# A small transformer tower on one core: start, shift of the middle maximum, expert schedule and last sums rearranged

## Chip, cores, metric

One core of one Trainium2 chip. The time is the device time of one execution in microseconds (us). TensorE multiplies matrices, VectorE, ScalarE and GpSimd (POOL in the rows) work elementwise, SyncE (SP) issues most transfers. PE is TensorE's matmul, PEld its weight load, DVE is VectorE and ACT is ScalarE.

## What is computed

32 images are cut into 16 patches each; with a class token that is 17 tokens of width 64 per image, 544 tokens in all. Four blocks follow, each added to the running value h:

```python
h = tokens(x) @ W.T + b; h = concat([cls_tok, h], axis=1)      # (32, 17, 64)
# layer 0 attention: keys softmaxed over tokens, lam = sm^T value, batch norm of lam
h = h + query @ batchnorm(einsum('bnd,bne->bde', softmax(key, axis=1), value))
# layer 0 ffn: 8 heads, 64 slices
sw  = softmax((x_mid @ W_slice + b_slice) / temp)              # tokens to slices
tok = einsum('bhnc,bhng->bhgc', fx_mid, sw) / (sw.sum(2)[..., None] + 1e-5)
att = softmax(q(tok) @ k(tok).T * SCALE)                       # slice attention
h = h + einsum('bhgc,bhng->bhnc', att @ v(tok), sw) @ W_out + b_out
# layer 1 attention: causal, relu, no softmax
h = h + (relu(mask(q @ k.T)) / row_counts) @ v @ Wo.T
# layer 1 ffn: 16 experts, the best two of each token
h = h + sum_e dispatch[..., e] * ((silu(x @ w1[e]) * (x @ w2[e])) @ w3[e])
```

Each block but the first reads the layer norm of h.

## The kernel before

The engines' programs are written out by hand, one block for each engine, with semaphores between them; the order in a block is the order in which the engine runs. Every matmul is recorded under the helper line 1188 (transposes 1195, shifts 1192).

**Start.** The pixels arrive in three channels of two halves; from each channel two chunks of 128 pixels per patch are made. `reorder` copies a chunk into an order in which TensorE can transpose it (ScalarE the even chunks, VectorE the odd ones), TensorE transposes it into PSUM, the same engine copies it out (`placed`), and TensorE multiplies it with the turned token weights into bank 3 (22 records per chunk). Ahead of this loop (lines 1296 to 1312) TensorE waits for the identity, runs fills (`keep_clock`, products whose result nobody reads), turns the token weights, waits for a small load, writes the bias rows into bank 3 and runs three more fills.

**Layer 0 and its folds.** While the attention of layer 0 runs, TensorE also multiplies weights together: `fold_logits` (line 1249) makes the slice logits' weights, `fold_second`, `fold_out` others. `k_sm` marks the softmaxed keys, which TensorE turns next (line 1347). VectorE reads the folded logits at line 934, after it has scaled q (line 893).

**Slice attention (lines 1567 to 1600, and the same loop on VectorE and ScalarE).** Six tiles of six images, NT = 6; the last has two. A tile has three pairs of images, p = 0, 1, 2 (the last tile one). Iteration i = 2 to 6 makes the slices of tile i - 1 and the attention of tile i - 2. Per pair: TensorE computes `logits` into banks 5 and 6, VectorE takes the maximum (line 1032), TensorE subtracts it (`attention_shift`, two products with a negated identity), ScalarE takes the exponential into `fe` (line 544), VectorE sums it and takes the reciprocal (1038, 1040), and GpSimd scales `etx` with it (764). The next pair's logits wait for the exponential, since they use the same banks. `norms(t)` (lines 990 to 1009) is a chain of four small steps on VectorE: sum, add 1e-5 (line 1001), reciprocal, product into `snT`; TensorE turns `snT` (`slices`), ScalarE copies it as blocks into `etx`. `r(t)` multiplies `fe` and `etx`, `products_back` follows, and VectorE masks its result into `pT` (line 1017). GpSimd meanwhile splits the expert weights in two parts (lines 743, 748).

**Layer norms.** `layernorm(k)` on TensorE runs `NORM_FILL[k]` fills, waits for the normalized tokens xn and turns them.

**Experts (lines 1683 to 1706).** Sixteen experts in eight pairs j; a pair has four units (an expert, half the tokens): two products each for w1 and w2 (`up`), SiLU on ScalarE (618), product on VectorE (1118), then `down(j - 1)`. The gate's weights per token are turned (`dispatch_turned`, after pair GATED), copied to `dispT`, and spread over the rows of a pair by a product (`dispatch(d)`, into bank 5, d = 0 to 15). VectorE multiplies a pair's output by it (`weighted(d)`, line 1166) into one of four shares, and GpSimd adds shares 0 to 13 into `total`. At the end TensorE sums the two experts in `total` and in the last two shares with `twin` (two stacked identities) in tiles of 51 tokens, and VectorE adds h and stores into xn (line 1180). SyncE stores two pieces, ScalarE one.

## Time and profile before

| what | us |
|---|---|
| median of 3 runs | 181.06 (180.54 to 183.86) |
| the profiled execution | 181.18 |
| its span, first to last instruction | 179.4 |
| busy: TensorE matmul, VectorE, ScalarE, GpSimd | 152.6, 110.5, 85.8, 69.0 |
| start until the last token product | 0 to 20 |
| layer 0 attention and folds | 20 to 46 |
| slice attention | 46 to 124 |
| layer 1 attention | 124 to 136 |
| experts, last sums | 136 to 173 |
| store until the end | 173.6 to 179.4 |

Busy times overlap, and a busy TensorE is not one at its peak. A row's "idle before" says how long the engine had stood still and who released it. The granted clock (PEclk) is a share of TensorE's full clock.

### The profile page before, as it was taken

The numbers are of one execution on the slowest core, as the hardware profiler recorded it, in microseconds if no ns is written. First come the engines' busy times: TensorE is split into PE (matmuls) and PEld (weight loads), VectorE is DVE, ScalarE is ACT, GpSimd is POOL, SyncE is SP. The second block draws the span as 40 slices with busy tenths as digits, with TensorE's granted clock in tenths as the row PEclk, the third lists the DMA queues.
The fourth block names the chain that finished last, engine by engine and source line by source line (L and its number), as shares of the span: only waits on it lengthen the run. The fifth ranks groups of instructions, "written<-read, shape, count | busy, mean of one in ns | idle before, by whom it ended". The sixth has DMA issues, their size and how long they took to land.

```text
span 179.4 us, 5796 instructions
## 1 busy us (share of the span) xinstructions
PE 152.6 (85%) x2392; PEld 122.8 (68%) x2392; DVE 110.5 (62%) x297; ACT 85.8 (48%) x199; POOL 69.0 (38%) x145
## 2 busy tenths in 40 slices
PE   6699989987978665999898979999898799999840
PEld 5398968876746453886775868888697677778430
DVE  3122557389786869839868694746265984757620
ACT  0423173422557693745776665571424555446400
POOL 7772007404675629354494553120000001544510
PEclk9999999699999999569999999999969999999998
DMA  4931124992000000000000000000000000000001
GB/s 134 242 77 23 21 53 109 216 220 52 5 0 0 0 4 4 4 0 4 4 4 0 4 5 4 4 5 4 0 4 0 0 0 0 5 0 0 0 5 30
DMA packets 9797, 5.58 MB, mean 31 GB/s; under 512 B 5098, under 2 KB 9194, under 8 KB 9772
## 3 DMA queue, kind: packets, MB, share of 16 engines
q1 hardware_dynamic: 9270, 4.37, 12.2%
q10 hardware_dynamic: 502, 0.85, 1.9%
q8 instruction: 19, 0.31, 0.7%
q14 instruction: 6, 0.05, 0.1%
HBM read 5.08 MB, written 0.14 MB: 29 GB/s over the span
## 4 chain that ended last, share of the span: by engine, by line
PE 45%; DVE 25%; ACT 8%; issue 8%; POOL 6%; DMA 2%; ACTq 1%; POOLq 1%; DVEq 0%
PE bank L1188 38%; POOL total L793 6%; PE bank L1195 5%; DVE usum L1038 3%; DVE nsum L1001 2%; DMA rowbias<-in_L_tok_b_dram 2%; DVE umax L1032 2%; PE bank L1192 2%; ACT etx L375 2%; DVE snT L1008 1%; DVE pT L1017 1%; DVE nsum L999 1%; DVE region L1118 1%; ACT sexp L491 1%; ACT fe L544 1%
## 5 line engine op out<-in xcount | busy, mean ns | idle before, releaser
L793 POOL TENSOR_TENSOR total<-total,fe 128x272 f32<-128x272 f32 x14 | 10.7, 766 | 41.7 <-DVE fe L1166 41.7
L1188 PE MATMUL bank<-ident 128*128 128x128 f32 x102 | 17.7, 331 | 2.3 <-POOL ident L662 1.6
L1188 PEld LDWEIGHTS bank<-ident 128*128 128x128 f32 x102 | 15.4, 234 | 4.4 <-issue 2.4
L618 ACT ACTIVATE region<-bank 128x272 f32<-128x272 f32 x32 | 12.6, 405 | 11.7 <-PE bank L1188 10.1
L764 POOL TENSOR_TENSOR etx<-etx,urec 128x272 f32<-128x272 f32 x16 | 10.4, 650 | 17.1 <-DVE urec L1040 17.1
L1118 DVE TENSOR_TENSOR region<-region,bank 128x272 f32<-128x272 f32 x32 | 13.3, 436 | 5.2 <-ACT region L618 3.6
L524 ACT ACTIVATE region<-bank,imgmask 128x512 f32<-128x512 f32 (+1 forms) x17 | 11.6, 686 | 5.4 <-PE bank L1188 5.3
L375 ACT ACTIVATE region<-bank 128x272 f32<-128x272 f32 (+1 forms) x19 | 8.3, 434 | 10.2 <-PE bank L1195 7.8
L1188 PE MATMUL bank<-sn,region 64*64 64x64 f32 x512 | 12.0, 229 | 1.2 <-ACT fe L544 1.1
L1188 PEld LDWEIGHTS bank<-sn,region 64*64 64x64 f32 x512 | 10.0, 139 | 4.4 <-issue 2.8
L1032 DVE TENSOR_REDUCE umax<-bank 128x8 fp32r<-128x512 f32 x16 | 10.7, 669 | 3.5 <-PE bank L1188 3.4
L1038 DVE TENSOR_REDUCE usum<-fe 128x8 f32<-128x512 f32 x16 | 10.8, 673 | 2.9 <-ACT fe L544 2.9
L544 ACT ACTIVATE fe<-bank 128x512 f32<-128x512 f32 x16 | 9.4, 593 | 5.3 <-PE bank L1192 5.3
L1188 PE MATMUL bank<-xS,w1h 128*128 128x272 f32 x32 | 10.0, 313 | 1.1 <-DVE region L1118 0.9
L754 POOL TENSOR_TENSOR sw<-sexp,srec 128x512 f32<-128x512 f32 x6 | 6.3, 1043 | 11.2 <-DVE srec L988 11.2
L375 ACT ACTIVATE etx<-bank 64x204 f32<-64x204 f32 (+1 forms) x24 | 7.6, 317 | 6.0 <-DVE snT L1008 5.5
L1188 PE MATMUL bank<-etx,fe 128*64 128x34 f32 x256 | 9.8, 239 | 0.6 <-ACT etx L375 0.4
L1192 PE MATMUL bank<-umax,negid 128*128 128x256 f32 x32 | 7.9, 334 | 2.5 <-DVE umax L1032 2.5
L1188 PEld LDWEIGHTS bank<-etx,fe 128*64 128x64 f32 x256 | 9.2, 154 | 1.4 <-ACT etx L375 0.6
L387 ACT ACT_TABLE_LOAD x6 | 7.7, 1283 | 4.3 <-issue 4.2
L1166 DVE TENSOR_TENSOR fe<-region,bank 128x272 f32<-128x272 f32 x16 | 6.8, 435 | 4.8 <-issue 2.3
L1188 PE MATMUL bank<-xS,w2h 128*128 128x272 f32 x32 | 9.2, 288 | 0.0
(258 smaller groups left out, 377.0 us busy)
## 6 DMA issues: line engine op xcount, KB each, us to landing
w<-in_L_ffn_w_dram SPq DMA_DIRECT2D x5, 512.0 KB, 8.1
region<-in_x_dram ACTq DMA_DIRECT2D x3, 256.0 KB, 7.1
region<-in_x_dram SPq DMA_DIRECT2D x3, 256.0 KB, 6.0
region<-in_L_tok_W_dram SPq DMA_DIRECT2D x1, 192.0 KB, 3.4
wfx_a<-in_L_ffn_W_fx_dram SPq DMA_DIRECT2D x1, 128.0 KB
wx_a<-in_L_ffn_W_x_dram SPq DMA_DIRECT2D x1, 128.0 KB
wout<-in_L_ffn_W_out_dram SPq DMA_DIRECT2D x1, 128.0 KB, 2.3
out_dram<-xn SPq DMA_DIRECT2D x1, 63.8 KB
```

Source lines behind the costliest of these rows:

```text
L375: return nc.scalar.activation(dst, src, ACT.Copy)
L524: nc.scalar.activation(zx[0:q, t % 2, p, :], bank[7][0:q, :], ACT.Copy, scale=imgmask[0:q, p:p + 1]).then_inc(s["z_sb"], 1)
L544: nc.scalar.activation(by_parity(fe[:, t % 2, p]), both_parities(t), ACT.Exp).then_inc(s["u_exp"], 1)
L618: nc.scalar.activation(silu[:, n % SILUS, :], bank[2 * n % RING][:, 0:HALF], ACT.Silu).then_inc(s["e_silu"], 1)
L764: nc.gpsimd.tensor_tensor(mine, mine, urec[:, t % 2, p, :].unsqueeze(2).unsqueeze(3).to_broadcast([128, H, 2, N]), ALU.mult).then_inc(s["u ...
L793: nc.gpsimd.tensor_tensor(mine, mine, share[:, d % SHARES, :], ALU.add).then_inc(s["e_acc"], 1)
L1032: nc.vector.tensor_reduce(umax[:, t, p, :].rearrange("p (k q) -> p k q", q=2), both_parities(t), AX_X, ALU.max).then_inc(s["u_max"], 1)
L1038: nc.vector.tensor_reduce(usum[:, t % 2, p, :], fe[:, t % 2, p], AX_X, ALU.add).then_inc(s["u_sum"], 1)
L1118: nc.vector.tensor_tensor(hid[:, n % HIDS, :], silu[:, n % SILUS, :], bank[(2 * n + 1) % RING][:, 0:HALF], ALU.mult).then_inc(s["e_hid"], 1)
L1188: return nc.tensor.matmul(o, l, r, start=start, stop=stop)
L1192: return nc.tensor.matmul(o, negid[0:n, 0:n], less, start=False, stop=True, skip_group_check=True)
L1195: return nc.tensor.transpose(o, i, ident[0:n, 0:n])
```

## The change

- Start: the fills read a tile that VectorE has zeroed (`first_clock`, eight ahead of the token weights, four behind), the token weights are turned into bank 2, VectorE takes the even chunks and ScalarE the odd ones, and the bias rows are written behind the transposes of chunk 0.
- Layer 0: the fold of the logits is done in two halves, the second behind `fold_out`; some fills fall away.
- Slice attention: for p = 1 of the five full tiles VectorE itself subtracts the maximum, from PSUM into `fe`, and ScalarE's exponential works in place; the next logits wait for the subtraction. Line 1001 adds a constant. In iterations 2 and 3 the order of steps is another on all three engines, three fills are added in iteration 3, and the maximum of a next pair is taken inside `norms`.
- Last layer norm: 3 fills, h turned by six transposes, 6 fills, in place of 13 fills; ScalarE copies the turned h into `total`.
- Experts: the turned gate comes a pair earlier (GATED = 1), and every pair from the third on spreads two weights, one ahead of `down` and one behind it; VectorE copies half of `dispT`. GpSimd adds 12 shares, and TensorE sums `total`, shares 12 and 13, and shares 14 and 15 in three rounds of four tiles of 128 tokens and one of 32. h is in `total` already, so the end is a copy (VectorE the 512 tokens, ScalarE the rest), and SyncE issues both stores.

```diff
-    NORM_FILL = (4, 8, 6, 13)
+    NORM_FILL = (4, 8, 6, 6)
+        WHOLE = T // 128
+        LONG = WHOLE * 128
+        ADDED = 2 * (PAIRS - 2)
+        def on_vector(t, p):
+            return pairs[t] > 1 and p == 1
-        DISPATCHED = {3: ((0,), (1,), (2,)), 4: ((3,), (4,), (5,)), 5: ((), (6,), (7,)), 6: ((), (8,), (9,)), 7: ((), (10,), (11,))}
+        DISPATCHED = {j: ((), (2 * j - 4,), (2 * j - 3,)) for j in range(2, PAIRS)}
         GATED = min(DISPATCHED) - 1
...
             sp.wait_ge(s["e_res"], 1)
-            sp.dma_start(slot_out(ov, 0), slot_in(0)).then_inc(s["stored"], 16)
-            sp.dma_start(ov[(NT - 1) * R:T, :], xn[0:T - (NT - 1) * R, NT - 1, :]).then_inc(s["stored"], 16)
-            sp.wait_ge(s["stored"], 48)
+            sp.dma_start(tokens[0:LONG, :].rearrange("(g p) d -> p g d", p=128), xn[:, 0:WHOLE, :]).then_inc(s["stored"], 16)
+            sp.wait_ge(s["e_rest"], 1)
+            sp.dma_start(tokens[LONG:T, :], xn[0:T - LONG, WHOLE, :]).then_inc(s["stored"], 16)
+            sp.wait_ge(s["stored"], 32)
...
+                    if on_vector(t, p):
+                        act.wait_ge(s["u_less"], shifted(t, p, True))
+                        nc.scalar.activation(fe[:, t % 2, p], fe[:, t % 2, p], ACT.Exp).then_inc(s["u_exp"], 1)
...
+            act.wait_ge(s["h_turned"], 1)
+            act.wait_ge(s["const"], CONSTS)
+            for c0, b_, n in ((0, 2, 2 * FULL), (FIRST, 3, REST)):
+                evac(blocked(total[0:D, c0:c0 + n * HW]), own(bank[b_][0:D, :], n)).then_inc(s["h_sum"], 1)
...
-            for d in range(2 * (PAIRS - 1)):
+            for d in range(ADDED):
                 pool.wait_ge(s["e_w"], d + 1)
...
+            nc.vector.memset(xc[:, 0:2, :], 0.0).then_inc(s["warm"], 1)
...
-                nc.vector.tensor_tensor(nsum[:, t % 2, 0:n, 0:im], nsum[:, t % 2, 0:n, 0:im],
-                                        EPSC[:, 0:1].unsqueeze(1).to_broadcast([P, n, im]), ALU.add).then_inc(s["n_step"], 1)
+                nc.vector.tensor_scalar(nsum[:, t % 2, 0:n, 0:im], nsum[:, t % 2, 0:n, 0:im], EPS, None, ALU.add).then_inc(s["n_step"], 1)
+                meanwhile()
...
+                    if on_vector(t, p):
+                        dve.wait_ge(s["u_max"], u + 1)
+                        if t >= 2:
+                            dve.wait_ge(s["r_ps"], t - 1)
+                        nc.vector.tensor_tensor(by_parity(fe[:, t % 2, p]), both_parities(t),
+                                                umax[:, t, p, :].bitcast(F32).rearrange("p (k q) -> p k q", q=2).unsqueeze(3).to_broadcast([128, HH, 2, S]),
+                                                ALU.subtract).then_inc(s["u_less"], 1)
...
+            cp(xn[:, 0:WHOLE, :], bank[0][:, 0:WHOLE * D].rearrange("p (g d) -> p g d", g=WHOLE)).then_inc(s["e_res"], 1)
...
+            pe.wait_ge(s["warm"], 1)
+            first_clock(8)
             pe.wait_ge(s["ident"], 2)
-            keep_clock(7, 5)
...
+            first_clock(4)
...
+                if k == 0:
+                    first_rows()
+                    pe.wait_ge(s["tokwT_sb"], 1)
...
+            def tokens_turned():
+                pe.wait_ge(s["h_upd"], 3)
+                for t in range(NT):
+                    last = tr(bank[2 + t // FULL][0:D, t % FULL * P:(t % FULL + 1) * P], h[:, t, :], P)
+                last.then_inc(s["h_turned"], 1)
+
             def layernorm(k):
+                if k == 3:
+                    keep_clock(7, 3)
+                    tokens_turned()
                 keep_clock(7, NORM_FILL[k])
...
-            keep_clock(7, 3)
-            fold_logits()
+            fold_logits(0)
...
-            keep_clock(7, 3)
+            keep_clock(7, 2)
...
             fold_out()
-            keep_clock(4, 2)
+            pe.wait_ge(s["ws_ps"], 1)
+            fold_logits(1)
...
             def attention_shift(t, p):
-                if 0 <= t < NT and p < pairs[t]:
+                if 0 <= t < NT and p < pairs[t] and not on_vector(t, p):
...
+                    elif p >= 1 and on_vector(t, p - 1):
+                        pe.wait_ge(s["u_less"], shifted(t, p - 1, True))
...
-                slices(i - 1)
-                attention_shift(i - 2, 0)
                 if i == 2:
+                    attention_shift(0, 0)
+                    slices(1)
+                    logits(0, 1)
                     z(1)
-                    logits(0, 1)
                     token_products(2)
-                    attention_shift(0, 1)
                 else:
-                    r(i - 3)
-                    logits(i - 2, 1)
+                    if i == 3:
+                        keep_clock(4, 3)
+                        attention_shift(1, 0)
+                        slices(2)
+                        logits(1, 1)
+                        r(0)
+                    else:
+                        slices(i - 1)
+                        attention_shift(i - 2, 0)
+                        r(i - 3)
+                        logits(i - 2, 1)
...
+                if n == 1:
+                    pe.wait_ge(s["h_sum"], 2)
...
+            def sums(v, first, last, weighted=None):
+                for g in range(WHOLE):
+                    if weighted is not None and g % 2 == 0:
+                        pe.wait_ge(s["e_w"], weighted + g // 2 + 1)
+                    done = mm_(bank[0][:, g * D:(g + 1) * D], v[:, g * 128:(g + 1) * 128], twin[:, :], first and g == 0, last and g == WHOLE - 1)
...
-            pe.wait_ge(s["e_acc"], 2 * (PAIRS - 1))
+            pe.wait_ge(s["e_acc"], ADDED)
             sums(total, True, False)
-            pe.wait_ge(s["e_w"], 2 * PAIRS)
-            sums(shares[:, (2 * PAIRS - 2) % SHARES * HALF:(2 * PAIRS - 2) % SHARES * HALF + TP], False, True).then_inc(s["e_fin"], 1)
+            for d in (ADDED, ADDED + 2):
+                c0 = d % SHARES * HALF
+                sums(shares[:, c0:c0 + T], False, d == ADDED + 2, d)
```

## Rows read from the trace of the kernel before

**Rows 1.** The page's chain that ended last, shares of the span by engine
```profile
PE 45%; DVE 25%; ACT 8%; issue 8%; POOL 6%; DMA 2%; ACTq 1%; POOLq 1%; DVEq 0%
```

**Rows 2.** Windows: length, busy PE, PEld, DVE, ACT, POOL, PEclk, DMA, GB/s
```profile
72.50:79.30 6.80, 6.43 (x123) 6.00 (x126) 3.76 (x9) 3.36 (x7) 3.52 (x4) 0.50 0.01 2
130.50:133.90 3.40, 3.40 (x33) 3.28 (x29) 2.22 (x14) 0.38 (x2) 0.00 (x0) 0.50 0.02 5
68.40:83.80 15.40, 13.01 (x268) 10.64 (x266) 11.45 (x24) 7.81 (x15) 9.21 (x11) 0.78 0.01 3
83.80:95.00 11.20, 10.29 (x270) 8.08 (x266) 9.05 (x22) 7.42 (x15) 6.47 (x7) 1.00 0.01 3
```

**Rows 3.** Chain that ended last, first 50 us: start, duration, what
```profile
6.78 3.22 PE bank L1188 x8
10.00 1.71 PE bank L1195 x8
...
16.61 0.59 PE bank L1195 x4
...
18.63 1.70 PE bank L1188 x44
```

**Rows 4.** Timeline of VectorE: start, duration, engine, line, operation, [idle before]
```profile
6.54 0.79 DVE L799 COPY xre<-region 128x512 f32<-128x512 f32 x1 [3.41 <-DMA region<-in_x_dram]
```

**Rows 5.** Timeline of layer 0: the logit fold and the softmaxed keys
```profile
28.26 2.26 PE L1188 MATMUL bank<-wslice,wxT 64*128 64x64 f32 x16
...
28.48 0.72 DVE L871 TENSOR_TENSOR smT<-kexp,krec 64x544 f32<-64x544 f32 x1
```

**Rows 6.** Line 1001 (ns min/median/max); timeline of GpSimd and VectorE
```profile
L1001 DVE TENSOR_TENSOR nsum<-nsum,eps_col x6: 378/860/1068, 53.8 to 105.0; 128x24 f32<-128x24 f32 x5, 128x8 f32<-128x8 f32 x1
...
69.12 1.26 POOL L748 TENSOR_TENSOR w1l<-w,w1h 128x512 fp32r<-128x512 f32 x1
...
69.36 1.07 DVE L1001 TENSOR_TENSOR nsum<-nsum,eps_col 128x24 f32<-128x24 f32 x1
```

**Rows 7.** Timeline of TensorE in iterations 3 and 4: the slices, and r twice
```profile
71.53 0.63 PE L1195 MATMUL bank<-ident,snT 128*128 128x128 f32 x4 [1.46 <-DVE snT L1008]
...
72.89 2.78 PE L1188 MATMUL bank<-etx,fe 128*64 128x34 f32 x48 [0.36 <-ACT etx L375]
...
86.91 1.59 PE L1188 MATMUL bank<-etx,fe 128*64 128x34 f32 x48
```

**Rows 8.** Timeline of iteration 4: a subtraction from PSUM, a shift, pT
```profile
86.35 0.68 DVE L981 TENSOR_TENSOR sexp<-bank,smax 128x512 f32<-128x512 f32 x1
...
89.97 0.49 PE L1192 MATMUL bank<-umax,negid 128*128 128x256 f32 x2
...
91.17 0.58 DVE L1017 TENSOR_TENSOR pT<-bank,same 128x408 f32<-128x408 f32 x1 [1.26 <-PE bank L1188]
```

**Rows 9.** Timeline of the last layer norm: fills on TensorE, xn on VectorE
```profile
131.51 4.30 PE L1188 MATMUL bank<-ident 128*128 128x128 f32 x26
...
134.20 0.56 DVE L845 TENSOR_TENSOR xn<-xc,rstd 128x384 f32<-128x384 f32 x1
```

**Rows 10.** Timeline of the experts: the gate's last step, first products of pairs
```profile
144.76 0.26 DVE L1159 TENSOR_TENSOR gsplit<-gw,gsplit 128x96 fp32r<-128x96 f32 x1
...
145.19 0.39 PE L1188 MATMUL bank<-xS,w1h 128*128 128x272 f32 x1
...
157.47 0.29 PE L1188 MATMUL bank<-xS,w1h 128*128 128x272 f32 x1
...
160.99 0.29 PE L1188 MATMUL bank<-xS,w1h 128*128 128x272 f32 x1
```

**Rows 11.** Timeline: 128-column weights on TensorE; then the tail
```profile
20.46 1.10 PE L1188 MATMUL bank<-fold,wfx_a 65*128 65x64 f32 x8
...
171.42 0.92 PE L1188 MATMUL bank<-twin,total 128*64 128x64 f32 x24 [0.59 <-POOL total L793]
...
173.08 0.55 DVE L1180 TENSOR_TENSOR xn<-h,bank 128x384 f32<-128x384 f32 x1 [1.50 <-PE bank L1188]
```

More of the change, by code:

```diff
@@ L265, in vit_tower_kernel, with shifted @@
         block = ctx.enter_context(nc.Block())
+        def on_vector(t, p):
+            return pairs[t] > 1 and p == 1
+        def shifted(t, p, mine):
+            return sum(1 for v in range(t + 1) for q in range(pairs[v]) if on_vector(v, q) == mine and (v, q) <= (t, p))
         def row(v):
@@ L392, in _ @@
             act.wait_ge(s["tokwT_ps"], 1)
[L393 to L396 removed]
+            evac(tokwT[:, :, :], bank[2][:, 0:NCH * D].rearrange("p (k d) -> p k d", k=NCH)).then_inc(s["tokwT_sb"], 1)
+            for k in range(1, NCH, 2):
+                reorder(k, act, evac, s["re_odd"])
                 act.wait_ge(s["pix_ps"], k + 1)
@@ L568, in _ @@
             spread_z(0, 2)
-            for i in range(2, NT + 1):
-                slices(i - 1)
-                slice_attention_exp(i - 2, 0)
-                if i == 2:
-                    blocks(1)
+            slice_attention_exp(0, 0)
+            slices(1)
+            slice_exp(2)
+            blocks(1)
+            slice_attention_exp(0, 1)
+            spread_z(1, 0)
+            spread_z(1, 1)
+            keep_products(2)
+            slice_attention_exp(0, 2)
+            spread_z(1, 2)
+            for i in range(3, NT + 1):
+                if i == 3:
+                    slice_attention_exp(1, 0)
+                    blocks(2)
+                    slices(2)
+                else:
+                    slices(i - 1)
+                    slice_attention_exp(i - 2, 0)
                 if i < NT:
                     slice_exp(i)
-                if i >= 3:
-                    r_out(i - 3)
+                r_out(i - 3)
                 spread_z(i - 1, 0)
@@ L1209, in keep_clock, with first_clock @@
                     mm_(bank[b_][:, 0:128], ident[:, :], ident[:, :])
+            def first_clock(n):
+                for _ in range(n):
+                    blank = xc[:, 0:2, :].rearrange("p t d -> p (t d)")
+                    mm_(bank[7][:, 0:128], blank, blank)
+            pe.wait_ge(s["warm"], 1)
+            first_clock(8)
             pe.wait_ge(s["ident"], 2)
-            keep_clock(7, 5)
             pe.wait_ge(s["tokw_in"], 16)
             for k in range(NCH):
-                last = tr(bank[0][:, k * D:(k + 1) * D], tokw[:, k * 128:(k + 1) * 128], D)
+                last = tr(bank[2][:, k * D:(k + 1) * D], tokw[:, k * 128:(k + 1) * 128], D)
             last.then_inc(s["tokwT_ps"], 1)
@@ L1247, in fold_out, with fold_logits @@
                 last.then_inc(s["wvo_ps"], 1)
-            def fold_logits():
-                pe.wait_ge(s["f0_in"], 5 * 16)
-                pe.wait_ge(s["wT_sb"], 3)
-                for i in range(2):
-                    half = slice(i * D, (i + 1) * D)
-                    if i:
-                        pe.wait_ge(s["ws_ps"], 1)
-                    for k in range(HH):
-                        last = mm_(bank[6][:, (i * HH + k) * S:(i * HH + k + 1) * S], once(wxT[half, k, :, :]), wslice[half, :])
-                    last.then_inc(s["ws_ps"], 1)
+            def fold_logits(i):
+                if i == 0:
+                    pe.wait_ge(s["f0_in"], 5 * 16)
+                    pe.wait_ge(s["wT_sb"], 3)
+                half = slice(i * D, (i + 1) * D)
+                for k in range(HH):
+                    last = mm_(bank[6][:, (i * HH + k) * S:(i * HH + k + 1) * S], once(wxT[half, k, :, :]), wslice[half, :])
+                last.then_inc(s["ws_ps"], 1)
             def fold_grams():
@@ L1654, in dispatch_turned @@
                 pe.wait_ge(s["g_disp"], 1)
-                for t in range(NT):
+                for t in (t + i * NT // 2 for t in range(NT // 2) for i in range(2)):
                     i = t // (NT // 2)
@@ L1673, in dispatch @@
                     dispT[:, i * HALF:(i + 1) * HALF]).then_inc(s["db_ps"], 1)
-            def sums(v, start, stop):
-                for t in range(NT):
-                    for a in range(2):
-                        c0 = t * R + a * HW
-                        last = mm_(bank[t // (NT // 2)][slot_rows(a), t % (NT // 2) * D:(t % (NT // 2) + 1) * D], v[:, c0:c0 + SL],
-                                   twin[:, :], start and t % (NT // 2) == 0, stop and t % (NT // 2) == NT // 2 - 1)
-                return last
+            def sums(v, first, last, weighted=None):
[3 more added lines that the diff above has]
+                    done = mm_(bank[0][:, g * D:(g + 1) * D], v[:, g * 128:(g + 1) * 128], twin[:, :], first and g == 0, last and g == WHOLE - 1)
+                if last:
+                    done.then_inc(s["e_fin"], 1)
+                rest = mm_(bank[1][0:T - LONG, 0:D], v[:, LONG:T], twin[:, :], first, last)
+                if last:
+                    rest.then_inc(s["e_fin"], 1)
             pe.wait_ge(s["moe_in"], 16)
```

122 lines of the change are left out of this document (54 added, 68 removed).

## The prediction

> **What bounds the kernel now.** I read the page's chain first, then the granted clock by stretches, then the timeline of five places that the diff touches. TensorE holds the largest share of the chain and VectorE the second; neither alone is the bound [rows 1]: the kernel is one long relay between them, with ScalarE in between. So an edit pays where it shortens a hand-over, and an edit on an engine that waits there costs nothing. In the windows the reader is to see two things: two stretches of 6.80 and 3.40 us ran at half clock, which is TensorE's lower level (1.2 instead of 2.4 GHz), and the iteration of the slice-attention loop that contains the first of them took 15.4 us where its neighbour took 11.2 [rows 2].
>
> **The start (lines 1211 to 1313).** The chain shows the bias product and the fills behind it for 3.22 us from 6.78, then eight transposes of the first two pixel chunks (1.71, for four later 0.59), and the last two token products end at 18.63 + 1.70 = 20.33 [rows 3]. But VectorE's first rearranged chunk is ready at 6.54 + 0.79 = 7.33 [rows 4]; it is chunk 1 now and chunk 0 after the change: TensorE is late by 2.67 us, because bias and fills stand in front. The change puts the transposes of chunk 0 first and the bias product behind them, and the fills run before the data arrive, on a zeroed tile that doesn't wait for the identity. The clock's row gives no low level here, but four transposes in 0.86 (half of 1.71) against 0.59 later do; I go by the durations. If TensorE reaches its higher level by 7.4: 0.6 + 0.8 (bias, about half of a cold 1.6) + 0.6 puts the first token product at 9.4; six token groups of 0.85 and four transposes of 0.59 are 7.5, end 16.8, gain 3.5. If it stays low, the fills also end a little later (my estimate is 7.6): 7.6 + 0.9 + 1.6 + 0.9 = 11.0 against 10.00 + 1.71 = 11.7, gain 0.7. Since 12 fills of 128 columns instead of 8 now run almost without a break, I lean to the first end and take 2.8. The swap of the two rearranging engines costs nothing: each still has three chunks. The small loads that follow need no earlier arrival that I can find.
>
> **Layer 0.** Sixteen products of the logit fold ran from 28.26 for 2.26 us, behind three fills, and the softmaxed keys were ready at 28.48 + 0.72 = 29.20 [rows 5]. The transposes of them had to wait for the fold until 30.5. Now half the fold (1.13) comes first and its other half goes behind fold_out, where TensorE waits for the batch statistics anyway (it replaces fills there). Gain 30.5 - 29.2 = 1.3, less a hand-over: 1.2. Bounds 0.3 (if the second half, 1.1, delays the attention products) and 1.3. The folded logits are read by VectorE only after q is scaled, so their lateness has that cover.
>
> **The norm's addition (line 1001)** adds a constant column to a 128x24 tile: two SBUF inputs. It took 0.378 at best, 0.86 in the median and 1.07 at most; the longest began at 69.36 and ended at 70.43, when GpSimd's product that began at 69.12 ended (70.38) [rows 6]. So the long ones are waits for GpSimd. The new form has one SBUF input and a constant. No row shows this form beside GpSimd; its cost lies between next to nothing and what it is now, and I take the 0.378, the row that runs beside an idle GpSimd. That is 0.7 off the longest, 0.5 off the median one.
> The Trainium skill ("SBUF — State Buffer", Who interferes with whom) says the same of two SBUF inputs and a GpSimd instruction that reads SBUF, and the trace agrees (1.07 against 0.378). It also says that tensor_scalar between SBUF tiles can enter a two-port mode and then be blocked just the same; by that the sum would have nothing for this edit. It is a rival below.
>
> **The first loop iterations (i = 2, 3).** Iteration 3 is 15.4 - 11.2 = 4.2 us longer than the next [rows 2]. TensorE waits 1.46 for the normalized slices and then the 48 products of r take 2.78 instead of 1.59 [rows 7]. That ratio, 1.75, over the 6.80 us at half clock gives 6.8 x (1 - 1/1.75) = 2.9. Before the clock fell, TensorE had done little for some microseconds and stood idle for those 1.46. The change fills exactly this gap: three fills, the shift ahead of the slices, VectorE's maximum taken inside the norm steps, and the norm 0.7 shorter. That maximum waits for the logits of tile 1, and the norm's reciprocal, the slices and all of r stand behind it; the logits are due while the norm's sum still runs, so at most a few tenths are lost. I take the whole 2.9 for the level and 0.7 of the wait: 3.6. Bounds: 0.7 (the level falls all the same) and 4.2.
>
> **The later iterations (i = 4 to 6).** For the middle image pair of a tile (p = 1) the shift leaves TensorE (two products, 0.49) and becomes a VectorE subtraction of 128x512 from PSUM, 0.69 by the nearest row of that form; VectorE stands idle 1.26 in front of pT, at just this place [rows 8]. The next logits now wait for the subtraction and no longer for ScalarE's exponential; behind them on TensorE stand weights_T and the next shift. Walking one iteration with these durations: the new subtraction fits into the idle time, products_back starts 0.4 earlier, the norm is 0.4 to 0.5 shorter, and 11.2 becomes 10.7. The exponential of p = 1 goes from SBUF to SBUF and waits for nothing new. Three iterations: 1.5. Bounds: 0 (the idle time is gone, VectorE sets the pace) and 3 x 0.9 = 2.7.
>
> **Last layer norm.** Thirteen fills (26 records, 4.30) end at 135.8, while xn was ready at 134.20 + 0.56 = 134.76 [rows 9]. Now: 3 fills, six transposes of h, 6 fills. At the low level of this stretch [rows 2] these 24 records still take nearly 4 us; at the higher one TensorE would be free a microsecond earlier. Bounds 0.1 and 1.0; I take 0.4, as that stretch's surroundings don't change. The new wait in front of the second expert unit is for ScalarE's two copies of h into total (together about as many columns as VectorE's 0.56 for xn [rows 9]); all experts stand behind it, but the copies begin with xS still being split, about a microsecond ahead of that unit.
>
> **Expert stage.** The gate's last step begins at 144.76 and lasts 0.26; pair 2 begins at 145.19, pair 5 at 157.47, pair 6 at 160.99 [rows 10]. Pairs 2 to 4 took 12.28, with 0 + 3 + 3 spreads, a steady pair with two spreads 3.52. The new plan gives every pair from 2 on two spreads: 3 x 3.52 = 10.56, plus the 12 turning products that move one pair forward (0.7, from 24 records in 0.92 of 64 columns, now 102 [rows 11]). The turning products meet a gate that ends at 145.02, so no new wait. 12.28 - 11.26 = 1.0; the first pair waits a little for the copies: 0.8. Bounds 0 and 1.0. GpSimd adds 12 instead of 14 shares and leaves the chain.
>
> **The tail.** Before, 24 + 24 records with 64-column weights, 24 of them in 0.92; VectorE's last addition (0.55) began at 173.08; TensorE was free at 171.42 - 0.59 = 170.83, held by GpSimd [rows 11]. After, three rounds of four 128-column tiles and a rest. Eight records with 128-column weights took 1.10 [rows 11], so a round is about 1.0, although it has fewer products. 170.8 + 3.0 = 173.8 against 173.08, and the final step is a copy of 256 instead of an addition of 384 columns (0.2 less): loss 0.5. Bounds: gain 0.5 (records as cheap as the narrow ones), loss 1.0. One queue has two stores to issue, as it has now; the ScalarE store falls away.
>
> **Sum.** 2.8 + 1.2 + 3.6 + 1.5 + 0.4 + 0.8 - 0.5 = 9.8. The profiled execution took 181.2 (span 179.4 and 1.8 around it), the median of the runs is 181.06, so it stands for them. 181.2 - 9.8 = 171.4.
>
> **Rivals.**
> The addition is still held by GpSimd: 0.7 of iteration 3 and about 1.1 of the later three come back, 173.2. For it: the page's sentence; against it: no row. 0.20.
> The clock falls in iteration 3 all the same: + 2.9, 174.3. For it: TensorE still waits on VectorE there, and many of its products are 64 wide; against: the three fills. 0.20.
> The start stays at the low level: + 2.1, 173.5. For it: eight fills early on did not suffice before. 0.10.
> Gains hidden behind VectorE, which gets 5 x 0.69 more and is busy 9.05 of 11.2 [rows 2]: loop 0, and the expert stage and start half: about 177.8. 0.05.
> The other side: TensorE loses fills in layer 0 and before the experts. If it then stays at 1.2 GHz from the end of layer 0 into the loop, each microsecond costs 2.9 / 6.8 = 0.43. From 23 us more at the low level on, the gain of 9.8 is gone; from 31 us on the kernel is over 2% slower. 38 us (35 to 73) would give 171.4 + 16 = 187. Against it: fills remain at every norm. 0.03.
> My forecast has 0.42; its own range is 169 to 173. About 2% (3.6 us) is what a measurement of this kernel can tell from no change. Faster by more: the first four cases, 0.92; within: 0.05; slower: 0.03. The range for all reaches from 167.5 (start, iteration 3, loop and last norm all at their good ends: 0.7 + 0.6 + 1.2 + 0.6 = 3.1 more, and a margin) to 175.5, past the second rival.
>
> **What would show it.** Right: first transposes at about 7.4, last token product near 17; keys turned at once after their softmax; no half-clock window in iteration 3 and about 10.7 us per later iteration; line 1001 below 0.4 throughout; pairs of 3.5 us from the second on; a last round ending about 3 us after the last spread. Wrong: a half-clock stretch of 7 us in the loop, VectorE without idle time before pT and iterations of 11 us or more, tile rounds far from 1.0, or token products that still begin past 11 us.

## The result, and the profile after

| | before | after |
|---|---|---|
| median of the runs, us | 180.8 (4 runs, 179.2 to 183.9) | 168.05 (4 runs, 166.8 to 169.0) |
| ratio, with its 95% interval | | 0.932 (0.922 to 0.942) |
| the profiled execution, and its span | 181.18, 179.4 | 168.5, 166.8 |
| mean granted clock in it | 0.959 | 0.976 |

The kernel is 12.7 us faster in the profiled executions, where the forecast had 9.8 (171.4). The median, 168.05, lies inside the forecast's full range (167.5 to 175.5), but below its own range of 169 to 173. The table cuts both spans at the same instructions; iterations of the slice attention are cut at the first product of the slice logits. TensorE's first transposes of xn end "start" (23.26 before, 19.99 after), "layer 0" (44.78, 41.37), "iterations" (126.03, 117.76) and "last norm" (135.64, 126.11).

| stage | before | after | gain | forecast |
|---|---|---|---|---|
| start | 23.26 | 19.99 | 3.27 | 2.8 |
| layer 0 | 21.52 | 21.38 | 0.14 | 1.2 |
| iteration 2 | 8.78 | 7.96 | 0.82 | 3.6 with iteration 3 |
| iteration 3 | 15.38 | 12.33 | 3.05 | |
| iterations 4 to 6, to the norm | 42.22 | 41.24 | 0.98 | 1.5 |
| last norm | 9.61 | 8.35 | 1.26 | 0.4 |
| experts, to the spreads of shares 14 and 15 | 34.67 | 33.71 | 0.96 | 0.8 |
| from there to the last copy on VectorE | 2.77 | 3.91 | -1.14 | -0.5 with the copy |
| the copy, the stores, the end | 6.32 | 3.07 | 3.25 | 0 |

(The first 15 us of the slice attention are equal within 0.01, and the stages add up to 12.6, the difference of the spans.) Three rows stand out: layer 0 gave nothing, the last norm too much, and the end of the kernel gave 3 us that no step had forecast.

The page's chain of the kernel after, by engine; it answers to [rows 1]. GpSimd has almost left it (1%, 6% before), and the DMA share is now the wait for pixels:

```profile
PE 48%; DVE 28%; ACT 11%; DMA 4%; issue 4%; ACTq 1%; POOL 1%; DVEq 0%; POOLq 0%
```

Windows of the kernel after, columns as in [rows 2]:

```profile
25.50:32.40 6.90, 6.42 (x55) 5.22 (x57) 3.59 (x9) 1.98 (x3) 4.50 (x7) 0.51 0.55 118
...
64.19:76.52 12.33, 10.72 (x273) 8.46 (x271) 11.57 (x25) 8.14 (x16) 9.96 (x11) 1.00 0.02 4
76.52:87.41 10.89, 9.89 (x268) 7.83 (x264) 9.82 (x23) 7.42 (x15) 6.48 (x7) 1.00 0.01 3
117.76:126.11 8.35, 7.39 (x108) 6.37 (x109) 3.94 (x19) 3.17 (x7) 0.00 (x0) 1.00 0.00 0
```

Iteration 3 (second row) has no half-clock stretch any more. There is one of 6.90 us in layer 0 (first row), and none in the last norm. The profile before has a third one beside the two of [rows 2], which the prediction did not see: 31.5 to 34.9 us, in layer 0 (granted clock 0.50).

TensorE's timeline at the start, and then two pieces of the chain (start, duration, what); they answer to [rows 3, 4]:

```profile
7.38 0.66 PE L1220 MATMUL bank<-ident,xre 128*128 128x128 f32 x4 [0.79 <-DVE xre L817]
7.97 0.91 PE L1213 MATMUL bank<-rowbias,rowkind 2*128 2x384 f32 x2
8.80 0.66 PE L1220 MATMUL bank<-ident,xre 128*128 128x128 f32 x4
9.39 0.91 PE L1213 MATMUL bank<-tokwT,region 128*64 128x64 f32 x22
```

```profile
2.83 7.17 DMA region<-in_x_dram
...
15.46 1.60 PE bank L1213 x44
```

TensorE now waits for the data (0.79), and the last token products end at 17.06 instead of 20.33. A part of these 3.3 us belongs to the profile before alone. There TensorE was still slow in the first token products and the transposes behind them (later ones take 0.91 and 0.66):

```profile
11.63 1.54 PE L1188 MATMUL bank<-tokwT,region 128*64 128x64 f32 x22
13.11 1.12 PE L1195 MATMUL bank<-ident,xre 128*128 128x128 f32 x4
```

In the other profile of that program (only its last store differs, first experiment below) these rows took 1.04 and 0.66, and the last token products ended at 18.90. Against that one the start gains 1.8.

Line 1020, the norm's addition, in ns (min/median/max), and in the timeline one of the six beside GpSimd's product; they answer to [rows 6]:

```profile
L1020 DVE TENSOR_SCALAR nsum<-nsum x6: 373/742/902, 50.4 to 97.0; 128x24 f32<-128x24 f32 x5, 128x8 f32<-128x8 f32 x1
```

```profile
74.74 1.26 POOL L766 TENSOR_TENSOR w2l<-w,w2h 128x512 fp32r<-128x512 f32 x1
...
75.14 0.90 DVE L1020 TENSOR_SCALAR nsum<-nsum 128x24 f32<-128x24 f32 x1
```

The addition still ends when GpSimd ends (76.04 and 76.00): one SBUF input and a constant did not free it.

The timeline of the middle pair of iteration 4, which answers to [rows 8], and of the tail, which answers to [rows 11]:

```profile
82.63 0.69 DVE L1056 TENSOR_TENSOR fe<-bank,umax 128x512 f32<-128x512 f32 x1
83.29 0.58 DVE L1036 TENSOR_TENSOR pT<-bank,same 128x408 f32<-128x408 f32 x1
...
159.82 0.51 PE L1213 MATMUL bank<-dispT,sel 128*128 128x272 f32 x2
160.16 1.23 PE L1213 MATMUL bank<-twin,total 128*128 128x64 f32 x10
161.32 2.60 PE L1213 MATMUL bank<-twin,fe 128*128 128x64 f32 x20
...
163.73 0.42 DVE L817 COPY xn<-bank 128x256 f32<-128x256 f32 x1 [2.65 <-PE bank L1213]
```

The idle time before pT is gone, as forecast; the three rounds follow each other without a gap, 1.2 to 1.3 us each.

### The profile page after: what moved, and what is told of

Its sections match the earlier page's. It is cut to its first block, busy times and chain, and to the rows that moved or that the text cites. A ratio compares the mean times of both kernels' runs of the same rounds, so it can differ in the third digit from the quotient of the medians.

```text
span 166.8 us, 5745 instructions
## 1 busy us (share of the span) xinstructions
PE 145.7 (87%) x2364; PEld 117.4 (70%) x2364; DVE 114.5 (69%) x304; ACT 86.0 (52%) x201; POOL 67.6 (41%) x143
## 4 chain that ended last, share of the span: by engine, by line
PE 48%; DVE 28%; ACT 11%; DMA 4%; issue 4%; ACTq 1%; POOL 1%; DVEq 0%; POOLq 0%
PE bank L1213 42%; PE bank L1220 5%; DMA region<-in_x_dram 4%; DVE usum L1064 3%; DVE umax L1051 3%; DVE nsum L1020 2%; ACT region L528 2%; ACT etx L379 2%; PE bank L1217 1%; DVE snT L1027 1%; ACT fe L547 1%; DVE nsum L1018 1%; DVE region L1139 1%; DVE lstats L853 1%; DVE xn L864 1%
## 5 line engine op out<-in xcount | busy, mean ns | idle before, releaser
L811 POOL TENSOR_TENSOR total<-total,fe 128x272 f32<-128x272 f32 x12 | 9.2, 769 | 39.3 <-DVE fe L1191 39.3
L639 ACT ACTIVATE region<-bank 128x272 f32<-128x272 f32 x32 | 12.6, 405 | 10.6 <-PE bank L1213 10.4
L782 POOL TENSOR_TENSOR etx<-etx,urec 128x272 f32<-128x272 f32 x16 | 10.4, 650 | 12.7 <-DVE urec L1066 12.6
L1213 PE MATMUL bank<-ident 128*128 128x128 f32 x72 | 10.4, 292 | 0.0
L552 ACT ACTIVATE fe<-bank 128x512 f32<-128x512 f32 x11 | 6.5, 596 | 6.7 <-PE bank L1217 6.7
L1213 PEld LDWEIGHTS bank<-ident 128*128 128x128 f32 x72 | 9.1, 199 | 0.4
L1213 PE MATMUL bank<-xS,w2l 128*128 128x272 f32 x32 | 9.2, 289 | 0.0
L1213 PE MATMUL bank<-xS,w1l 128*128 128x272 f32 x32 | 9.2, 288 | 0.0
L1213 PE MATMUL bank<-etx,fe 128*64 128x34 f32 x256 | 8.7, 225 | 0.6 <-ACT etx L379 0.3
```

The lines of the kernel that those rows point to most:

```text
L639: nc.scalar.activation(silu[:, n % SILUS, :], bank[2 * n % RING][:, 0:HALF], ACT.Silu).then_inc(s["e_silu"], 1)
L782: nc.gpsimd.tensor_tensor(mine, mine, urec[:, t % 2, p, :].unsqueeze(2).unsqueeze(3).to_broadcast([128, H, 2, N]), ALU.mult).then_inc(s["u ...
L811: nc.gpsimd.tensor_tensor(mine, mine, share[:, d % SHARES, :], ALU.add).then_inc(s["e_acc"], 1)
L1213: return nc.tensor.matmul(o, l, r, start=start, stop=stop)
```

## The experiments

All start from the changed kernel unless said otherwise. The times of one program differ by up to 4 us between executions (the kernel before by up to 7), and its mean granted clock differs with them. A stage is therefore read from the profiled execution, together with its granted clock; that is one execution for each kernel.

### The stores

```diff
-            sp.dma_start(tokens[0:LONG, :]..., xn[:, 0:WHOLE, :])
+            sp.dma_start(tokens[0:LONG // 2, :]..., xn[:, 0:WHOLE // 2, :])      # and ScalarE issues the other half
```

> The changed kernel with its store of 512 tokens cut in two halves of 256, the second issued by ScalarE; each half still spans 128 partitions. In the changed kernel 2.65 us pass from the end of VectorE's last copy to the end of the span, where it was 5.8 before. Layout theory (128 partitions instead of 51 let all DMA engines work): the end stays at 2.5 to 3.2, time 167.6 to 168.6. Queue theory (the store on ScalarE's queue was what came late): the end grows to 5 or more, time 170 or more.

The kernel before, its ScalarE store moved to SyncE:

```diff
             sp.dma_start(slot_out(ov, 0), slot_in(0))
+            sp.dma_start(slot_out(ov, 1), slot_in(1))
-            act.dma_start(slot_out(out.rearrange("b n d -> (b n) d"), 1), slot_in(1))
```

> The kernel before with its ScalarE store issued by SyncE, all three pieces in their old layout of 51 partitions. Layout theory: about 5.5 to 6.5 us still pass from the last addition to the end, time 180.5 to 182. Queue theory: that falls to 3 and the time to 178.

With two queues the changed kernel took 165.99 (ratio 0.932, 0.925 to 0.939), and its span ends 2.6 us after VectorE's copy, as with one (2.65). The kernel before with one queue took 179.11 (ratio 0.997, 0.991 to 1.004) and ended 4.97 after its addition, instead of 5.8. So of the 3.1 us between 5.8 and 2.65, 2.3 stay when both kernels use one queue (4.97 against 2.65), and the old kernel's second queue is worth 0.8 at most. That the 2.3 are the layout's is a conclusion: no run changes the number of partitions alone. The DMA view supports it. Each digit is the mean busy share of the core's 16 DMA engines in a fortieth of the window. First the kernel before from 173.6 us to the end, then the kernel before with one queue from 169.8, then the kernel after from 163.7:

```profile
DMA  0000000010112111111222222222211110000000
GB/s 0 0 0 0 0 0 0 18 32 12 16 23 28 14 32 25 23 28 30 42 55 53 56 51 56 55 53 53 53 39 37 35 28 12 0 0 0 0 0 0
```

```profile
DMA  0000000111112111111121222222222100000000
```

```profile
DMA  0000000000000000003887878773000000000000
GB/s 0 0 0 0 0 0 0 0 0 0 0 0 0 0 0 0 0 0 83 211 225 215 221 211 225 199 149 60 0 0 0 0 0 0 0 0 0 0 0 0
```

The same 0.14 MB in about as many packets (552 and 576) moved with 10 to 29% of the engines busy (digits 1 and 2) at up to 56 GB/s, and then with mostly 70 to 89% busy (7 and 8) at up to 225 GB/s. The Trainium skill ("DMA: Bandwidth & Descriptors", Why a DMA increments its semaphore by 16 and not by 1) says that the number of engines is the largest one up to 16 that divides the slowest dimension of both patterns. By that rule, as an estimate, the pieces of 51 partitions get 3 engines (0.19 of 16) and a tile of 128 gets all 16. The digits fit this: 1 and 2 lie about the 0.19, 7 and 8 far above it.

### The norm's addition

```diff
-                nc.vector.tensor_scalar(nsum..., nsum..., EPS, None, ALU.add)
+                nc.vector.tensor_tensor(nsum..., nsum..., EPSC[:, 0:1]..., ALU.add)
```

> The changed kernel with line 1020 back in its old form (a column of 1e-5 instead of a constant). Held either way: the addition lies where it lay in both kernels, about 0.38 at best and 0.9 at most, median 0.75 to 0.86, and the time stays within 0.5 of the changed kernel's 168.0. Rival, the forecast's own term: the new form had bought 0.5 to 0.7 per norm, so five long norms give back 1.5 to 2 and the time is 169.5 to 170.

```diff
+                gap = ps[:, :, GH * N:GH * N + im]           # unused columns of bank 3
-                nc.vector.tensor_reduce(nsum..., ps, AX_X, ALU.add)
+                nc.vector.tensor_reduce(gap, ps, AX_X, ALU.add)
-                nc.vector.tensor_scalar(nsum..., nsum..., EPS, None, ALU.add)
+                nc.vector.tensor_scalar(gap, gap, EPS, None, ALU.add)
-                nc.vector.reciprocal(nrec..., nsum...)
+                nc.vector.reciprocal(nrec..., gap)
```

> The changed kernel with the sum of the norm written into unused columns of PSUM bank 3, the constant added from PSUM to PSUM, and the reciprocal read from there. If the long additions are waits for GpSimd over SBUF, they fall to at most 0.45 each although the GpSimd products beside them are unchanged; five norms give back 0.3 to 0.5 each, time 166.0 to 167.0. Rival: their length comes from something else on VectorE (the operands, the semaphore before it), then the addition keeps a median over 0.7 and the time stays at 168.0; second rival: it shortens but the norm isn't what sets the pace, then the median is short and the time stays.

With the column again, the slice attention took 76.28 us from the layer norm to the next (76.39 with the constant), and the median was 166.21. The additions took 0.32 to 0.91 us (median 0.72). The form makes no difference. In PSUM the additions are short, with GpSimd's product running beside one of them; line 1021 in ns, then the timeline of both engines, then the windows of iterations 3 and 4:

```profile
L1021 DVE TENSOR_SCALAR bank<-bank x6: 175/192/192, 50.2 to 95.2; 128x24 f32<-128x24 f32 x5, 128x8 f32<-128x8 f32 x1
```

```profile
73.89 1.26 POOL L766 TENSOR_TENSOR w2l<-w,w2h 128x512 fp32r<-128x512 f32 x1
...
74.29 0.19 DVE L1021 TENSOR_SCALAR bank<-bank 128x24 f32<-128x24 f32 x1
```

```profile
63.34:75.66 12.32, 10.70 (x272) 8.45 (x270) 10.97 (x26) 8.32 (x17) 10.08 (x11) 1.00 0.02 4
75.66:86.07 10.41, 9.69 (x269) 7.70 (x265) 9.28 (x22) 7.34 (x15) 6.46 (x7) 1.00 0.01 3
```

Iteration 4 became 0.48 shorter, iteration 3 not at all (iteration 2, not shown, 0.70). The whole slice attention took 74.54, 1.85 less; the median was 165.39 (ratio 0.923, 0.908 to 0.937). The sum ahead of the addition and the reciprocal behind it took as long as with SBUF (medians 0.57 and 0.30 in both), and the gain is the addition's alone. So the long additions were waits for GpSimd over SBUF, in both forms.

### The subtraction on VectorE

```diff
-            return pairs[t] > 1 and p == 1
+            return t == 0 and p == 1
```

> The changed kernel with the subtraction for p = 1 back on TensorE in tiles 1 to 4 (tile 0 keeps it on VectorE); orders and fills as changed. By the changed trace the loop gained 0.35 per iteration: if the moved subtraction is its cause, iterations 4 and 5 take 11.2 again and the time is 169.2 to 169.6. Rival: VectorE's new 0.69 costs as much as the two products and the hand-over did, then iterations stay at 10.9 and the time at 168.0. Second rival, the forecast: 0.5 and more per iteration, time 170 or more.

The median was 169.55 (ratio 0.949, 0.938 to 0.959). Iterations 3 and 4 of its profile:

```profile
62.56:75.21 12.65, 11.35 (x274) 8.85 (x273) 10.88 (x24) 8.14 (x16) 9.97 (x11) 1.00 0.02 4
75.21:86.43 11.22, 10.33 (x271) 8.08 (x267) 9.07 (x22) 7.42 (x15) 6.47 (x7) 1.00 0.01 3
```

Each is 0.32 to 0.33 longer, and the slice attention as a whole 1.64 (78.03). From iteration 4 to the norm it is 1.3, so the moved subtraction accounts for all of the 0.98 that these iterations gained (why it is 0.35 more stays open), and it gives 0.3 in iteration 3 as well.

### Iteration 3 and the clock

```diff
                     if i == 3:
-                        keep_clock(4, 3)
```

> The changed kernel without the three fills of iteration 3; the order of steps there stays. If the fills hold the clock, a half-clock window comes back in iteration 3 with r(0) at 2.8 instead of 1.59, and the time is 170.5 to 171. Rival: the new order closed the gap by itself, then the granted clock is 1.00 throughout iteration 3 and the time is 167.6 to 168.2.

```diff
-                        keep_clock(4, 3)
-                        attention_shift(1, 0)
                         slices(2)
-                        logits(1, 1)
+                        attention_shift(1, 0)
                         r(0)
+                        logits(1, 1)                # ScalarE and VectorE in the old order too
```

> The changed kernel with iteration 3 wholly as before: no three fills, the slices ahead of the shift and r ahead of the next logits, on ScalarE and VectorE too. If fills or order keep the clock up, a half-clock window of some 6 to 7 us comes back there in the profile, iteration 3 takes 15.0 to 15.5 instead of 12.33, and the time is 170.5 to 171.5. Rival: the clock held because of what came earlier (the new start, layer 0), then iteration 3 takes at most 12.8 at a granted clock of 1.00 and the time is 168.

The last kernel of this group has that old order with the fills kept, and also the bias product of the start ahead of the pixels:

```diff
+            first_rows()
             first_clock(4)
...
                 if k == 0:
-                    first_rows()
```

> Two undone parts, read in their own stages. Iteration 3 in the old order but with the three fills: if the fills decide, it keeps a granted clock of 1.00 and takes 12.3 to 12.8; if the order decides, a half-clock window comes back and it takes 15. The start with the bias product ahead of the first transposes again, fills kept: the forecast's step has the first transposes late by the bias product, 0.9 of the 3.3 gained, so the last token product ends at about 17.9 instead of 17.06; rival: the bias fits in front of the data, then 17.1. Time 168 to 169, or 171 to 172 with the window.

None of the three had a low clock in iteration 3 of its profile. It took 12.33 without fills, 12.26 wholly as before, and 12.21 in the old order with fills (medians 169.83, 167.30 and 169.26). Here the window of iteration 3 of the second, at full clock in the old order; then layer 0, iteration 3 and the last norm of the kernel before with one queue:

```profile
60.99:73.25 12.26, 9.84 (x267) 7.71 (x265) 11.30 (x25) 8.20 (x16) 10.09 (x11) 1.00 0.02 4
```

```profile
21.83:41.74 19.91, 17.34 (x271) 14.63 (x269) 14.87 (x50) 8.20 (x21) 7.21 (x20) 1.00 0.78 147
65.36:80.86 15.50, 13.09 (x268) 10.71 (x267) 11.46 (x24) 7.80 (x15) 9.22 (x11) 0.78 0.01 2
123.08:131.43 8.35, 7.63 (x110) 6.61 (x111) 3.95 (x19) 3.17 (x7) 0.00 (x0) 1.00 0.01 2
```

Both profiles of the old program have the clock low there (0.78), and none of the twelve profiles of the new one or its variants. With the subtraction back on TensorE iteration 3 takes 12.65 at full clock, so of the 3.05 that it gained some 2.7 are the clock's and 0.3 the subtraction's. Neither the fills nor the new order of iteration 3 was needed for the full clock in these profiles. And with both in place the clock can still fall nearby: the kernel with the old plan of spreads (below), whose slice attention is that of the change, had a half-clock stretch in iteration 2 of its profile (8.56 instead of 7.84 with two store queues):

```profile
54.58:63.14 8.56, 6.44 (x124) 5.39 (x119) 7.52 (x14) 6.03 (x13) 3.94 (x4) 0.80 0.01 2
```

Both variants without the fills keep the start, layer 0 and iteration 2 of the change. TensorE's idle time ahead of the slices is 0.54 in the second kernel against 1.46 [rows 7], with the addition at 0.30 instead of 1.07; but a short addition in iteration 3 itself changed nothing above. Which of the earlier parts keeps the clock up stays open. The unprofiled runs of the kernel without fills had granted clocks of 0.945 to 0.955 and took 169.8 to 170.8, against 0.985 and 167.0 in the profiled one: their clock was low for longer, and without a trace it can't be said where; iteration 3 is not excluded.

The start of the third kernel, on TensorE:

```profile
6.76 0.91 PE L1214 MATMUL bank<-rowbias,rowkind 2*128 2x384 f32 x2 [1.18 <-DMA rowbias<-in_L_tok_b_dram]
7.60 1.16 PE L1214 MATMUL bank<-xc 128*128 128x128 f32 x8
8.59 1.84 PE L1221 MATMUL bank<-ident,xre 128*128 128x128 f32 x8
10.36 1.54 PE L1214 MATMUL bank<-tokwT,region 128*64 128x64 f32 x22
```

The last token products end at 18.47 instead of 17.06 (16.4 to 17.4 in the profiles of the eleven kernels with the new start): 1.4 of the 3.3, more than the bias product's 0.9, since the fills behind it (in their old place again) stand in the way too, and the clock is low for the first token product (1.54 against 0.91).

### Layer 0

```diff
+            keep_clock(7, 3)
             fold_logits(0)
...
-            keep_clock(7, 2)
+            keep_clock(7, 3)
```

> The changed kernel with three fills ahead of the first half of the logit fold and three instead of two behind the turned keys, as in the kernel before. In the changed profile the clock was low for 6.9 us in layer 0. If the missing fills let it fall, the granted clock is 1.00 from the last token product to the layer norm of the slice attention, that stage takes 19.4 to 19.9 instead of 21.4 in every profile, and the median drops to 166 to 167. Rival: the fall has another cause (it appears in some executions of both kernels), then it appears here too and the median stays at 167 to 168.5.

The median was 165.40 (165.04 to 166.59; ratio 0.925, 0.916 to 0.934). Layer 0 of its profile and the turning of the softmaxed keys in it, then the same of the kernel with iteration 3 wholly as before, whose clock happened not to fall, then the turned keys in the profile of the kernel after:

```profile
19.30:38.06 18.76, 16.37 (x267) 14.04 (x265) 14.87 (x50) 8.21 (x21) 7.22 (x20) 1.00 0.58 111
25.33 0.92 PE L1213 MATMUL bank<-ident,smT 64*64 64x64 f32 x24
```

```profile
19.79:38.28 18.49, 15.35 (x258) 13.06 (x256) 14.85 (x50) 8.19 (x21) 7.20 (x20) 1.00 0.63 122
25.77 0.92 PE L1214 MATMUL bank<-ident,smT 64*64 64x64 f32 x24 [0.76 <-DVE smT L890]
```

```profile
25.98 1.54 PE L1213 MATMUL bank<-ident,smT 64*64 64x64 f32 x24 [0.75 <-DVE smT L890]
```

At full clock layer 0 takes 18.5 without the fills, 18.8 with them, and 19.91 in the kernel before with one queue (first row of its fence above): the change's own gain is 1.4. Of the ten profiles of the changed kernel and its variants without these fills, eight lost part of the clock there (20.0 to 21.4 us) and two did not; both with the fills kept it (this one and the last kernel below). The three unprofiled runs of this kernel had granted clocks of 0.990 to 0.997, those of the kernel after 0.965 to 0.984. Without the fills TensorE stands idle for 0.75 ahead of the turned keys, and in the profile after the clock fell there, at 25.5; but with the same idle time the middle one of the three profiles kept it, and the profile before lost it at 31.5 with its fills in place. So the fall came less often with the fills, and what else decides it is open. The fall cost 2.9 in the changed profile; with the fills that would have been 2.6 less.

### The experts and the tail

```diff
-        DISPATCHED = {j: ((), (2 * j - 4,), (2 * j - 3,)) for j in range(2, PAIRS)}
+        DISPATCHED = {3: ((0,), (1,), (2,)), 4: ((3,), (4,), (5,)), 5: ((), (6,), (7,)), ...}
```

> The changed kernel with the gate's weights turned a pair later again and the spreads in their old plan of 3, 3, 2, 2, 2 per pair. The forecast's term: pairs 2 to 4 take 1.0 more, time 169.0. Rival: the expert stage's gain came from the clock or from VectorE's half of the copy, then pairs 2 to 4 stay and the time is 168.0 to 168.3.

```diff
-        ADDED = 2 * (PAIRS - 2)
+        ADDED = 2 * (PAIRS - 1)
...
-            for d in (ADDED, ADDED + 2):
+            for d in (ADDED,):
```

> The changed kernel with GpSimd adding 14 shares and TensorE summing in two rounds instead of three. TensorE's theory (the three rounds of 1.2 stand in a row and the last begins 1.4 after its shares are ready): one round less ends 0.5 to 0.8 earlier, time 167.3. Rival: GpSimd holds the first round as in the kernel before (share 13 lies at about 160.8), then nothing changes or 0.3 is lost, 168.0 to 168.3.

The old plan of spreads took 167.34 (ratio 0.938, 0.927 to 0.949). Pairs 0 and 1, then pairs 2 to 4 (the gate's weights turned in the second), in its profile and in that of the kernel after:

```profile
127.56:134.65 7.09, 6.16 (x40) 4.71 (x41) 6.54 (x24) 3.16 (x9) 0.00 (x0) 1.00 0.00 0
134.65:146.40 11.75, 11.74 (x93) 9.28 (x91) 7.56 (x20) 6.22 (x19) 3.62 (x5) 1.00 0.01 2
```

```profile
128.60:136.23 7.63, 6.68 (x52) 5.23 (x52) 7.05 (x25) 3.16 (x9) 0.00 (x0) 1.00 0.00 0
136.23:146.95 10.72, 10.72 (x80) 8.51 (x79) 7.42 (x18) 6.14 (x19) 3.34 (x5) 1.00 0.01 2
```

The sums are 18.84 and 18.35, against 19.37 before: the plan gives 0.5. The other 0.5 comes with what this kernel keeps, such as the copy of dispT shared by two engines; no run separates it. Neither rival was whole.

With two rounds the median was 167.38 (ratio 0.937, 0.925 to 0.950). VectorE's copy begins 3.49 after the last spreads instead of 3.91:

```profile
157.18 0.52 PE L1213 MATMUL bank<-dispT,sel 128*128 128x272 f32 x2
158.29 1.30 PE L1213 MATMUL bank<-twin,total 128*128 128x64 f32 x10 [0.59 <-POOL total L811]
159.53 1.33 PE L1213 MATMUL bank<-twin,fe 128*128 128x64 f32 x10
```

A round less saves 1.2, and TensorE waits for GpSimd again (0.59 and hand-overs): 0.4 is left.

### Three edits together

The kernel has the fills of layer 0, the norm in PSUM and the two rounds, as shown above.

> The changed kernel with three edits that were measured one by one: the fills of layer 0 back (stage of layer 0 at full clock, 18.3 us instead of 21.4), the norm's sum and addition in PSUM (1.8 less from the layer norm of the slice attention to the next), and two rounds of sums (0.4 less). If they add, the kernel with the layer-0 fills alone (165.4) loses another 2.2: 163.2, range 162.5 to 164, and the granted clock is 0.99 or more. Rival: one takes the place of another, above all the clock falls elsewhere as VectorE's and TensorE's steps shift against each other, then the time is 164.5 to 165.5 with a window at half clock in the profile.

Iterations 3 and 4 in its profile:

```profile
60.20:72.53 12.33, 10.71 (x272) 8.46 (x270) 10.98 (x26) 8.32 (x17) 10.08 (x11) 1.00 0.02 4
72.53:82.94 10.41, 9.70 (x268) 7.69 (x264) 9.29 (x22) 7.35 (x15) 6.47 (x7) 1.00 0.01 3
```

The profiled execution took 162.81, and the stages are those of the single edits: layer 0 18.75 at full clock (the 18.3 of the expectation counts from 0.5 us after the first transposes), slice attention 74.41, spreads to copy 3.49. The median is 164.22 (162.8 to 165.3; ratio 0.923, 0.917 to 0.929), 0.2 above the range given: the unprofiled runs had granted clocks of 0.980 to 0.988 against 0.994, so part of the rival holds. It is faster than the kernel before; its interval overlaps that of the changed kernel (0.922 to 0.942), so the gain over that one rests on the profiles, 162.8 against 168.5.

## Why the prediction was right, and where not

The direction and most terms held, but part of the agreement of the number is luck. The forecast missed 3.1 us at the stores, got more from the start and the last norm than the change gives, because the one execution before had slow stretches there, got less from layer 0, because the one after had one there, and had the norm's addition wrong. And 168.05 is inside the full range only by its margin: the good ends that it adds up give 171.4 - 3.1 = 168.3.

- **Start, right.** The transposes begin at 7.38 (7.4 said), the first token product at 9.39 (9.4), the last ends at 17.06 (16.8 at the good end); 3.27 where 2.8 was taken between two ends. But 1.4 of the 3.27 is the slow stretch of the one profile before; against the other profile of that program the stage gained 1.8. The undone order gave back 1.4.
- **Layer 0, right in mechanism, and lost to the clock.** At full clock the gain is 1.4 (1.2 said), and TensorE now turns the keys as soon as they are ready. In the profiles compared it was 0.14, since the clock fell for 6.9 us, where it had fallen for 3.4 (31.5 to 34.9, at 0.50) before. The argument had named lost fills in layer 0 only in the rival of the other side, from the end of layer 0 on, not in the sum.
- **The norm's addition, wrong.** The step that failed is "I take the 0.378". The constant's form is held as the column's was (0.90 and 0.91 in the same iteration), and the rule of the Trainium skill that stood beside it as a rival ("SBUF — State Buffer", Who interferes with whom) agrees with the trace. The forecast's number survived because other terms were too small, which is luck.
- **Iterations 2 and 3, right in size, wrong in cause.** 3.87 was gained and 3.6 said. Of the 3.05 of iteration 3 some 2.7 are the clock's (2.9 said) and 0.3 the moved subtraction's, which had no term there; the 0.7 of its wait isn't there (iteration 3 takes 12.3 with a short addition too), and iteration 2 gave 0.82 that no term held. "The change fills exactly this gap" is not borne out: with the gap's fills and order taken away the clock stayed up in both profiles. What keeps it up is open.
- **Later iterations, half.** 0.35 in iteration 4 instead of 0.5, 0.98 instead of 1.5 in all. The moved subtraction gave 0.33 in iteration 4 (0.4 said for the earlier products_back). The norm's part is missing, and came (0.48 in iteration 4) when the addition went to PSUM.
- **Last norm, not the change's doing.** The kernel before takes 8.35 too when its clock holds (third row of the one-queue fence), and the changed one 9.30 when it falls. The 1.26 is the fall of 3.4 us that one profile had [rows 2] and the other not.
- **Experts, right in size.** Pairs 0 to 4 took 18.35, as the sum had it, but only 0.5 of the 1.0 is the plan's, to which the argument gave all of it.
- **Tail, mis-sized.** A round was said to be 1.0 and measured 1.2 to 1.3: the loss is 1.0, its bound, instead of 0.5.
- **The stores, missed.** The step that failed is "One queue has two stores to issue, as it has now; the ScalarE store falls away", costed at nothing. It looked at the queue and not at the shape. The end of the kernel became 3.1 us shorter: 2.3 with one queue on both sides, which goes with 128 partitions in place of 51, and at most 0.8 with the queue.

Sum of the misses: +3.1 for the stores, +0.9 last norm, +0.5 start, +0.3 iterations 2 and 3, +0.2 experts, -1.1 layer 0, -0.5 tail, -0.5 later iterations. That is 2.9, and leads (rounding aside) from 9.8 to the 12.6 of the spans. By the other profile of the program before, the start would gain 1.4 less, layer 0 1.6 less and the last norm 1.3 less: three terms of this list hang on single executions.

## What to carry to other kernels

Price a store by the shape of its outermost dimension as well as by its queue: the same bytes took 2.3 us more from 51 partitions than from 128, on one queue. Before an instruction is rewritten because GpSimd holds it, ask whether it can leave SBUF; another operand form did not help, PSUM did. And give a fill a price of its own when it is taken out: the six records ahead of a fold in layer 0 take 0.94 us of TensorE and made the stage 0.3 longer, and where they were missing the clock fell in eight of ten profiles, at a cost of up to 2.9.

## What was not expected of the hardware

- The place where TensorE's granted clock falls to half differs between executions whose programs don't differ there, and moves the time by 1 to 3 us: layer 0 took 18.5 us twice and 20.0 to 21.4 eight times, and iteration 2, with the addition in SBUF, took 7.8 to 8.0 at full clock and 8.56 in the one profile with a fall.
- A small addition of 128x24 took 0.19 us between PSUM columns while GpSimd worked on SBUF, and up to 0.91 between SBUF tiles.
- Stores of 0.14 MB in 256-byte rows ran at up to 56 GB/s from 51 partitions and at 225 GB/s from 128.
